# A feed-forward net whose second layer runs one step behind the first, with four slots for its rows

**Profiler page.** The page is one execution under the profiler, slowest core; times in us unless marked ns, Lnnn a source line. Parts: engine busy times, 40 slices in busy tenths (PEclk is TensorE's granted clock), DMA queues, the critical chain, the costliest instruction groups (busy, mean ns, idle before and its releaser), DMA issues.

```text
span 2689.9 us, 50782 instructions
## 1 busy us (share of the span) xinstructions
PE 2263.5 (84%) x13646; PEld 1874.6 (70%) x13647; DVE 1323.5 (49%) x3288; ACT 958.4 (36%) x2185; POOL 1617.7 (60%) x1719
## 2 busy tenths in 40 slices
PE   1299999988888888898888888888888999379998
PEld 1287777766766666676666766666766777269998
DVE  8644444443333433344443444544444788854444
ACT  8433333322222222222222222222222899235544
POOL 2577777777777777777777777777774000023332
PEclk6599999998888999889989999899999999579999
DMA  9766666554444444444444444444442899212221
GB/s 316 224 190 188 185 186 186 178 177 142 145 143 137 140 141 141 139 140 141 136 144 136 144 136 144 136 140 140 140 140 78 278 310 312 91 48 67 66 66 41
DMA packets 229947, 412.28 MB, mean 153 GB/s; under 512 B 38193, under 2 KB 129715, under 8 KB 229886
## 3 DMA queue, kind: packets, MB, share of 16 engines
q0 software_dynamic: 81296, 224.22, 29.0%
q1 hardware_dynamic: 147774, 186.59, 20.9%
q10 hardware_dynamic: 816, 0.79, 0.1%
HBM read 315.13 MB, written 96.32 MB: 153 GB/s over the span
## 4 chain that ended last, share of the span: by engine, by line
PE 37%; POOL 29%; issue 14%; DVE 12%; DMA 4%; DVEq 3%; ACT 1%; POOLq 0%; SPq 0%
POOL gath_raw L631 29%; PE ps L1569 11%; PE ps L1435 7%; PE ps L1358 4%; PE ps L1360 4%; DMA gath_raw<-xtab,srcI 3%; PE ps L1403 3%; PE ps L1445 2%; PE ps L1477 2%; DVEq L421 2%; DVE work L959 1%; DVE onehot L956 1%; DVE onehot L943 1%; DVE stats L847 1%; DVE stats L691 1%
## 5 line engine op out<-in xcount | busy, mean ns | idle before, releaser
L631 POOL DMA_INDIRECT gath_raw<-xtab,srcI x1563 | 1478.1, 946 | 476.4 <-issue 460.6
L1358 PE MATMUL ps<-gath_raw,onehot 128*128 128x256 f16 x1956 | 490.7, 287 | 203.7 <-DVE onehot L777 88.5
L1360 PE MATMUL ps<-gath_raw,onehot 128*128 128x257 f16 x1956 | 491.9, 287 | 0.0
L777 DVE SCALAR_TENSOR_TENSOR onehot<-ps,blkbase,dstF 128x512 f32 x489 | 352.3, 746 | 244.0 <-issue 208.3
L1435 PE MATMUL ps<-work,w_s 128*128 128x256 f32 x1568 | 409.0, 419 | 1.0
L1358 PEld LDWEIGHTS ps<-gath_raw,onehot 128*128 x1956 | 197.9, 101 | 295.6 <-issue 263.2
L1435 PEld LDWEIGHTS ps<-work,w_s 128*128 128x128 f32 x1568 | 323.2, 212 | 51.4 <-issue 0.3
L787 DVE TENSOR_TENSOR agg<-agg,ps x98 | 41.4, 423 | 524.3 <-PE ps L1360 524.1
L1569 PE MATMUL ps<-split_raw 128*128 128x256 f32 x2376 | 293.9, 285 | 1.7 <-DVE split_raw L1069 1.5
L1569 PEld LDWEIGHTS ps<-split_raw 128*128 128x128 f32 x2376 | 289.0, 193 | 2.4 <-issue 1.9
L1360 PEld LDWEIGHTS ps<-gath_raw,onehot 128*128 x1956 | 199.8, 102 | 40.6
(11 more groups left out here) (204 smaller groups left out, 3205.0 us busy)
## 6 DMA issues: line engine op xcount, KB each, us to landing
work<-x_in SPq DMA_DIRECT2D x98, 256.0 KB, 3.3
ff_d<-work SPq DMA_DIRECT2D x49, 512.0 KB, 2.8
gath_raw<-xtab,srcI POOLq DMA_INDIRECT x1563
agg<-x_in SPq DMA_DIRECT2D x14, 896.0 KB, 7.2
xtab<-gath_raw SPq DMA_DIRECT2D x14, 896.0 KB, 4.9
xt_d<-work SPq DMA_DIRECT2D x49, 256.0 KB, 4.2
q_d<-work SPq DMA_DIRECT2D x49, 256.0 KB, 2.6
work<-q_d SPq DMA_DIRECT2D x49, 256.0 KB, 3.4
```

Of the source, the lines that this page charges most:

```text
L631: e.indirect_dma_start(out=gath[:, TPG * s + t, 0:2 * D], out_offset=None, in_=xtab[:, :], in_offset=bass.IndirectOffsetOnAxis(ap=srcI[:, ...
L777: v.scalar_tensor_tensor(out=onehots[:, ds(p % OHN * TPG, TPG), :], in0=ps[:, columns:columns + 1, 0:P].to_broadcast(shape), scalar=blkbas ...
L1358: t.matmul(ps[:, ds(BG + k % 2, 1), 0:D], oh, gath[:, r, 0:D], start=False, stop=False, skip_group_check=True)
L1360: last = t.matmul(ps[:, ds(BG + k % 2, 1), 0:AGW], oh, gath[:, r, D:2 * D + 1], start=False, stop=q == TPG - 1, skip_group_check=True)
```

**Starting point.**

- median of 3 runs: 2692.0 us
- the profiled execution's own time: 2691.63 us
- its span: 2689.9 us
- TensorE busy (matmul): 2263.5 us, 84%
- GpSimd busy: 1617.7 us, 60%
- VectorE busy: 1323.5 us, 49%
- ScalarE busy: 958.4 us, 36%
- feed-forward matmuls (L1569), 2376 of them: 293.9 us busy, 1.7 us idle ahead of them

**Computes.**

```
xn  = layernorm(x);  x = x + gnn(xn, src, dst, W_l, b_l, W_r) + mix(xn, ...)      # untouched
xf  = layernorm(x)[None]
weights = xf @ wr + br
idx     = top_k(weights, 6250)[:, :6249]
h = gelu_tanh(take(xf, idx) @ w1 + b1)           # 256 -> 1024
y = (h @ w2 + b2) * take(weights, idx)           # 1024 -> 256
out = x + xf + zeros.at[idx].set(y)
```

**Modification.**

- The second layer of step i-1 follows the first layer of step i and the transposes of step i+1; after the loop comes the second layer of the last step alone.
- The hidden activations, their high part and their low part have two buffers each in place of one, taken by the parity of the step. ScalarE's gelu waits for the second layer of two steps before in place of one.
- VectorE's work behind the second layer moved into a function of its own and runs for step i-1 after the low parts of step i and of the next input.
- Gathered rows, their split parts and the output rows have four slots in place of three; the gathered and output rows moved to the memory of the edge stage's gather ring. The loops are unrolled by four.
- GpSimd scatters step i-3 behind the gather of step i, in place of step i-2, and three steps' scatters come after the loop in place of two.

```diff
-FSLOTS = 3
+FSLOTS = 4
...
-        frow = [part(pool2, 2048 + 1024 * k, (2, 2 * D)) for k in range(FSLOTS)]
+        frow = [part(gath_raw, 1024 * k, (2, 2 * D)) for k in range(FSLOTS)]
...
-        fo = [part(pool2, 6656 + 512 * k, (2, D)) for k in range(FSLOTS)]
-        fh = part(pool2, 8192, (HF // P, SB))
+        fo = [part(gath_raw, 1024 * FSLOTS + 512 * k, (2, D)) for k in range(FSLOTS)]
+        fh = [part(pool2, a, (HF // P, SB)) for a in (8192, 2048)]
...
-        fh_h = part(pool2r, 16384, (HF // P, SB))
+        fh_h = [part(pool2r, a, (HF // P, SB)) for a in (16384, 18432)]
...
-        fh_l = part(pool2r, 8192, (HF // P, SB))
+        fh_l = [part(pool2r, a, (HF // P, SB)) for a in (8192, 2048)]
...
# GpSimd
-                if past(i, 2):
-                    scatter(i - 2, (s + 1) % FSLOTS, 2, P)
+                if past(i, 3):
+                    scatter(i - 3, (s + 1) % FSLOTS, 2, P)
...
             steps(e, f_io, FSTEPS, FSLOTS, 2)
+            scatter(FSTEPS - 3, (FSTEPS - 3) % FSLOTS, 2, P)
             scatter(FSTEPS - 2, (FSTEPS - 2) % FSLOTS, 2, P)
             scatter(FSTEPS - 1, (FSTEPS - 1) % FSLOTS, 1, LASTSEL)
...
# VectorE
+            def f_body(i, s, j):
+                n = 1 if isinstance(i, int) and i == FSTEPS - 1 else 2
+                for h in range(4):
+                    e.wait_ge(f_hh, 4 * i + h + 1)
+                    c = slice(2 * h, 2 * h + 2)
+                    v.tensor_tensor(fh_l[s % 2][:, c, :], fh[s % 2][:, c, :], fh_h[s % 2][:, c, :].bitcast(f32),
+                                    ALU.subtract).then_inc(f_h, 1)
+                if not (isinstance(i, int) and i == FSTEPS - 1):
+                    f_low_x(i + 1, (s + 1) % FSLOTS)
+                if past(i, 1):
+                    e.wait_ge(f_o, i - 1)
+                    f_end(i - 1, (s + FSLOTS - 1) % FSLOTS, j - 1 + (s + FSLOTS - 1) // FSLOTS, 2)
             steps(e, f_body, FSTEPS, FSLOTS, 2)
+            e.wait_ge(f_o, FSTEPS - 1)
+            f_end(FSTEPS - 1, (FSTEPS - 1) % FSLOTS, (FSTEPS - 1) // FSLOTS, 1)
...
# ScalarE
-                    if past(i, 1):
-                        e.wait_ge(f_y_ps, i)
+                    if past(i, 2):
+                        e.wait_ge(f_y_ps, i - 1)
...
# TensorE
+            def f_second(i, s, n):
+                if past(i, 1):
+                    e.wait_ge(f_yb, i)
+                for u in range(n):
+                    for c in range(HF // P):
+                        if u == 0 and c % 2 == 0:
+                            e.wait_ge(f_h, 4 * i + c // 2 + 1)
+                        last = split_products(bank(BF)[:, u, :], [h_[s][:, c, u * P:(u + 1) * P] for h_ in (fh_h, fh_l)],
+                                              [w[:, c, :] for w in (fw2_h, fw2_l)], c == 0, c == HF // P - 1)
+                last.then_inc(f_y_ps, 1)
...
                 if past(i, 1):
-                    e.wait_ge(f_yb, i)
-                for u in range(n):
-                    for c in range(HF // P):
-                        if u == 0 and c % 2 == 0:
-                            e.wait_ge(f_h, 4 * i + c // 2 + 1)
-                        last = split_products(bank(BF)[:, u, :], [h_[:, c, u * P:(u + 1) * P] for h_ in (fh_h, fh_l)],
-                                              [w[:, c, :] for w in (fw2_h, fw2_l)], c == 0, c == HF // P - 1)
-                last.then_inc(f_y_ps, 1)
+                    f_second(i - 1, (s + 1) % 2, 2)
             steps(e, f_body, FSTEPS, FSLOTS, 2)
+            f_second(FSTEPS - 1, (FSTEPS - 1) % 2, 1)
```

More of the change, by code:

```diff
@@ L399, in build @@
         fstg = [pool2[:, 1760 + 2 * k:1762 + 2 * k].bitcast(i32) for k in range(FSLOTS)]
-        frow = [part(pool2, 2048 + 1024 * k, (2, 2 * D)) for k in range(FSLOTS)]
-        f_xh = [part(pool2r, 5120 + 512 * k, (2, SB)) for k in range(FSLOTS)]
-        f_xl = [part(pool2r, 14848 + 512 * k, (2, SB)) for k in range(FSLOTS)]
-        fo = [part(pool2, 6656 + 512 * k, (2, D)) for k in range(FSLOTS)]
-        fh = part(pool2, 8192, (HF // P, SB))
+        frow = [part(gath_raw, 1024 * k, (2, 2 * D)) for k in range(FSLOTS)]
+        f_xh = [part(pool2r, 4096 + 512 * k, (2, SB)) for k in range(FSLOTS)]
+        f_xl = [part(pool2r, 6144 + 512 * k, (2, SB)) for k in range(FSLOTS)]
+        fo = [part(gath_raw, 1024 * FSLOTS + 512 * k, (2, D)) for k in range(FSLOTS)]
+        fh = [part(pool2, a, (HF // P, SB)) for a in (8192, 2048)]
         f_junk = part(pool2, 10240, (2, D))
@@ L1071, in _, with f_end @@
             f_low_x(0, 0)
[L1073 to L1081, removed]
-                if past(i, 1):
-                    e.wait_ge(f_o, i)
+            def f_end(i, s, j, n):
                 for u in range(n):
@@ L1291, in _, with f_high @@
             f_copy(0, 0)
-            def f_high(i, h):
+            def f_high(i, s, h):
                 e.wait_ge(f_g, 4 * i + h + 1)
-                a.activation(fh_h[:, 2 * h:2 * h + 2, :], fh[:, 2 * h:2 * h + 2, :], ACT.Copy).then_inc(f_hh, 1)
+                a.activation(fh_h[s % 2][:, 2 * h:2 * h + 2, :], fh[s % 2][:, 2 * h:2 * h + 2, :], ACT.Copy).then_inc(f_hh, 1)
             def f_body(i, s, j):
@@ L1299, in f_body @@
                     e.wait_ge(f_h_ps, 4 * i + h + 1)
-                    if past(i, 1):
-                        e.wait_ge(f_y_ps, i)
+                    if past(i, 2):
+                        e.wait_ge(f_y_ps, i - 1)
                     for c in (2 * h, 2 * h + 1):
-                        last = a.activation(fh[:, c, :], bank(BB + h)[:, c % 2, :], ACT.Gelu_apprx_tanh,
+                        last = a.activation(fh[s % 2][:, c, :], bank(BB + h)[:, c % 2, :], ACT.Gelu_apprx_tanh,
                                             bias=fb1_s[:, c:c + 1])
                     last.then_inc(f_g, 1)
-                    f_high(i, h)
+                    f_high(i, s, h)
                 if not (isinstance(i, int) and i == FSTEPS - 1):
```

**Estimate beforehand.** TensorE was taken to bound the kernel in the feed-forward stage, with nothing to wait for. Plus 2.4 us at the start and 0.6 us at the end, together 3 us on 2692.0, gave 2695.0 us, range 2692.0 to 2698.5 us.

**Effect.** New time over old: 1.0019, so close to no change.

The changed kernel takes 2697.15 us (median of 34 runs, 2695.89 to 2698.53), the kernel before 2692.0 us (34 runs, 2690.46 to 2694.3). The ratio is 1.0019, with a 95% interval of 1.0014 to 1.0025, or +5.15 us (about 3.8 to 6.7 us).

What follows compares the result with a forecast made beforehand.

Steps and rivals of the forecast that it cites:

- the change gains nothing in the steady steps: Steady feed-forward steps: TensorE has nothing to wait for, so they should keep their 11.94 us.
- four slots and later scatters change nothing: Gather and scatter: rows already come in time; scatter waits one step longer, gather has one slot more, slack stays.
- the first steps get a pause of 2.4 us: Before step 1's first layer: waits of some 2.8 us, of which transposes cover 0.44, so plus 2.4 us, once.
- the pause costs only its own length: At step 1's first layer: the sum counted plus 2.4 us for the pause, and nothing for a clock fall.
- the end costs 0.6 us: Last second layer: it waits for VectorE's bias addition to clear its bank, 0.68 us, so plus 0.6 us.
- the fall was unlikely: After the new pause: clock falls back, 48 matmuls cost 2.9 us more, about 2698 us; slower by over 0.2%: 0.10.

**Why it is 5 us slower, and where the prediction held.**

The main cause of the 5.15 us is one pause of TensorE, 2.48 us long, where the software pipeline fills, together with the half clock that follows it. A wait that makes only this pause, put into the kernel before, cost 4.27 us (ratio 1.0015, interval 1.0006 to 1.0024), and in its trace the pause was 2.48 us and the 96 matmuls behind it took 1.63 us more than before; the change as a whole, on the same chip, cost 4.74 us (ratio 1.0017). Taking the pause out of the changed kernel, by turning step 1's rows in the middle of step 0's first layer, brought it to 2692.44 us, 1.0004 of the kernel before.

- **That the change gains nothing in the steady steps: right.** The forecast was that TensorE never waited there, so that moving the second layer one step back could hide nothing. 96 matmuls and 4 transposes took 11.94 us before and 11.96 us after. More room ahead of an engine that is already full is worth nothing.
- **That four slots and later scatters change nothing: right.** With those alone the kernel took 2691.7 us against 2691.18 us, ratio 1.0002 (interval 0.9993 to 1.0011).
- **That the first steps get a pause of 2.4 us: right in cause and size, one term of the path wrong.** The forecast added up what the last quarter of step 0's first layer still has to pass before step 1's input is split: two gelus, the high part, the input's copy and its low part, less the transposes. The trace shows 2.48 us of idle TensorE. The old order filled that time with a second layer, and the new one has none to run in its first step. The path is not quite the one named: the input's copy (0.58 us) was done before VectorE could use it, as VectorE first had to make the low part of the last quarter's hidden values (0.69 us), which the forecast left out. The two terms are of nearly one size, so that the sum still came out, which is luck.
- **That the pause costs only its own length: this step failed, though the time measured lies in the forecast's range, 2692.0 to 2698.5 us.** The forecast named the fall of the clock as the strongest way to a slower kernel and priced it at 2.9 us for 48 matmuls, but left it out of the sum of 3 us; only the upper end of the range took it in. It happened, in both traces of the changed kernel and in that of the kernel before with the one wait added. In the first of them, after 2.48 us without a matmul and 0.4 us into the next ones, the granted clock went from 1.00 to 0.50 (2.4 to 1.2 GHz) for 3.4 us, and 48 matmuls took 7.50 us in place of 5.76 us: 1.74 us more. The price named was too high: it was read from the first 48 matmuls of the stage, of which the kernel before ran nearly 6 us at half clock, where here it was 3.4 us. With 18 matmuls of no use put into the pause the clock stayed at 1.00, the 48 took 6.02 us, and the ratio was 1.0012: the engine has to be idle, not merely late. The Trainium skill, page "TensorE: Matmul & The Clock Gate", section "HAM oscillation — how this bites in real kernels", tells of a kernel in which the wait between bursts of matmuls lets the clock fall, so that the next burst starts slow. This case's traces agree that the clock falls behind a gap; but the gap here, 2.48 us, is shorter than the waits told of there, and in both traces of the changed kernel the next matmuls started at full clock and slowed only 0.4 and about 1 us later.
- **That the end costs 0.6 us: right in kind, a little too high.** The last second layer waits 0.78 us for the bias addition to clear its bank; net of what stood there before, the end is 0.41 us longer. With the pause out as well and the last layer in a bank of its own the kernel took 2691.56 us, ratio 1.0001.
- **That the fall was unlikely: not supported by the trace of the kernel before.** The forecast gave a slower kernel by over 0.2%, which it tied to this fall, a chance of 0.10. But the earlier stages of that trace hold 22 stretches of 2.0 to 3.0 us without a matmul that began at full clock, and in 21 of them the clock stood at 0.50 by 1.7 us after the next matmul at the latest. One of them, timeline and windows:

```profile
773.59 0.28 PE L1358 MATMUL ps<-gath_raw,onehot 128*128 128x256 f16 x1 [2.60 <-DVE onehot L777]
...
770.98:773.50 2.52, 0.01 (x1) 0.00 (x0) 1.11 (x3) 2.00 (x4) 1.91 (x3) 1.00 0.38 111
...
774.00:777.40 3.40, 3.36 (x17) 2.72 (x16) 0.61 (x5) 1.67 (x5) 2.73 (x3) 0.50 0.80 257
```

With the fall in the sum at its measured 1.74 us the forecast would have been 2696.7 us. That the result stayed within 0.2% is luck: the ratio is 1.0019, and its interval reaches 1.0025.

Pause, clock and end, with 0.30 us over 22 steady steps, add up to 4.9 us beside a measured 5.15 us. The 0.30 us stays unexplained. It goes with the new order of the layers: the 22 steps took 262.97 or 262.98 us in all five traces of kernels that have it, and 262.67 to 262.73 us in the three that don't, the one with the slots alone among them; but no wait in the trace carries it. The forecast of 2695.0 us was thus 2.15 us too low, and 1.74 us of that is the clock.

**What to carry to other kernels.**

Before moving a stage of a pipeline one step back, ask whether its engine waits at all: an engine that runs 96 matmuls in 11.50 us without a gap gives nothing back, and the fill and the drain of the deeper pipeline are then pure cost. Count what the fill leaves uncovered, and add what the clock loses behind it: here 1.74 us on top of a pause of 2.48 us. Whether the clock will fall can be looked up ahead of time, in what it did behind pauses of that length elsewhere in the trace of the kernel before. If the deeper pipeline is wanted all the same, bring the second step's input forward into the first step's matmuls, which took back most of it here.

**What the runs showed of the hardware.**

- An idle stretch of 2.48 us was enough to bring TensorE from full to half clock, in three traces of three; one of 0.78 us at the end of the stage was not (clock 1.00 before and after), and neither was 0.34 us.
- It is likely, not certain: of the 22 stretches of 2.0 to 3.0 us in the earlier stages of the kernel before, 21 were followed by the fall, and in the changed kernel one of 2.77 us was not (from 1131 us on; the clock stayed at 1.00 until 1139.5 us).
- The fall does not come at a fixed point. It came 0.4 us and about 1 us into the next matmuls in the two traces of the changed kernel, and already before the first of them where the wait alone was added to the kernel before. The price on top of the pause differed little: 1.74, 1.73 and 1.63 us.
